# Second-weight loads of layers 1 and 2 ordered behind block 0's gathered rows

## The diff under test

Ahead of the two loads of second weights for blocks 0 and 1, in layers 1 and 2 alone, SyncE also waits until both gathers of block 0 have landed. `s_xb[L][0]` counts 16 for each landed gather of even blocks, and BTT is 2.

```diff
                 else:
                     sp.wait_ge(s_zd, ZD_IN[L])
                     for k in range(2):
                         load_w1(0, k, first[k])
 
                     sp.wait_ge(s_gate, L + 1)
+                    sp.wait_ge(s_xb[L][0], 16 * BTT)
                     for k in range(2):
                         load_w2(0, k, first[k])
```

## What the kernel has to compute

```python
# layer 1; layer 2 is alike, with F = 512 and another router
idx = argmax(x @ Wr + br);  gate = softmax(x @ Wr + br)[idx]
for ei in range(8):
    h = gelu(xf @ W1[ei] + b1[ei])         # 256 -> F = 1024
    y = h @ W2[ei] + b2[ei]                # F -> 256
    out = out + y * (gate * (idx == ei))
x = x + out
```

## Baseline

| what | before |
|---|---|
| time, median of 3 runs | 1232.2 us (1229.84 to 1237.5) |
| span of the profiled execution | 1227.9 us (the profile gives no other time of this execution) |
| TensorE busy (matmul) | 1072.2 us, 87% |
| VectorE busy | 930.8 us, 76% |
| ScalarE busy | 639.8 us, 52% |
| GpSimd busy | 505.0 us, 41% |
| mean DMA rate over the span | 156 GB/s |
| DMA rate 734 to 741 us / 908 to 915 us | 335 / 379 GB/s |
| TensorE's granted clock in these two stretches | 0.50 / 0.50 |
| chain of waits: TensorE / VectorE / DMA | 71% / 13% / 6% |
| loads `scratch<-in_L_w` of 1024 KB, issue to landing (median) | 5.0 us |
| loads `z_tok<-in_L_w` of 1024 KB, issue to landing (median) | 7.0 us |

### Its profile

The page is one execution under the profiler, slowest core; times in us unless marked ns, Lnnn a source line. Parts: engine busy times, 40 slices in busy tenths (PEclk is TensorE's granted clock), DMA queues, the critical chain, the costliest instruction groups (busy, mean ns, idle before and its releaser), DMA issues.

```text
span 1227.9 us, 25728 instructions
## 1 busy us (share of the span) xinstructions
PE 1072.2 (87%) x7824; PEld 1000.5 (81%) x7824; DVE 930.8 (76%) x1607; ACT 639.8 (52%) x1358; POOL 505.0 (41%) x345
## 2 busy tenths in 40 slices
PE   5689876999999999999996747999768968789896
PEld 4478766999999999999995547999658956678785
DVE  6766796788888888888884966877548965867695
ACT  3334325677676776767753335765247725323221
POOL 5000004787887888888752014552026730000000
PEclk9799887999999999999997668999879988989899
DMA  7300136677778677777843136673356864030202
GB/s 195 108 18 4 53 105 236 199 227 235 230 227 256 208 250 231 222 246 222 248 81 86 35 120 245 234 254 91 101 189 208 259 191 137 1 100 23 91 14 69
DMA packets 82620, 191.90 MB, mean 156 GB/s; under 512 B 16882, under 2 KB 57602, under 8 KB 70274
## 3 DMA queue, kind: packets, MB, share of 16 engines
q1 hardware_dynamic: 60642, 151.01, 36.2%
q0 software_dynamic: 21920, 40.21, 13.3%
HBM read 158.01 MB, written 33.18 MB: 156 GB/s over the span
## 4 chain that ended last, share of the span: by engine, by line
PE 71%; DVE 13%; DMA 6%; issue 5%; ACT 2%; SPq 1%; POOL 0%; DVEq 0%; POOLq 0%; ACTq 0%
PE ps L816 22%; PE ps L817 22%; PE ps L818 22%; PE ps L945 2%; DVE hidden_lo L1765 2%; PE ps L828 1%; DMA w_raw<-z_rows,slot_rows 1%; DMA z_tok<-in_L_w 1%; DMA y_rows<-w_raw,slot_rows 1%; DVE featA_lo L1765 1%; DVE w_lo L1765 1%; DMA z_tok<-y_rows 1%; DVE featB_lo L1765 1%; DVE x_tok L2106 1%; DVE z_tok L2502 1%
## 5 line engine op out<-in xcount | busy, mean ns | idle before, releaser
L1508 ACT ACTIVATE hidden_f<-ps,b_block 128x256 f32<-128x256 f32 x432 | 222.2, 514 | 171.9 <-PE ps L818 169.1
L706 POOL DMA_INDIRECT x_tok<-z_gate_rows,slot_rows x76 | 208.4, 2742 | 235.0 <-DVE slot_rows L1940 159.8
L1509 ACT ACTIVATE hidden_hi<-ps,b_block 128x256 fp32r<-128x256 f32 x432 | 224.2, 519 | 0.0
L1765 DVE TENSOR_TENSOR hidden_lo<-hidden_f,hidden_hi 128x512 fp32r<-128x512 f32 x284 | 183.7, 691 | 30.5 <-ACT hidden_hi L1509 16.1
L816 PE MATMUL ps<-w_hi,featA_hi 128*128 128x256 f32 (+1 forms) x628 | 180.4, 287 | 8.4 <-DVE featA_lo L1765 3.5
L818 PE MATMUL ps<-w_hi,featA_lo 128*128 128x256 f32 (+1 forms) x628 | 179.7, 286 | 0.0
L817 PE MATMUL ps<-w_lo,featA_hi 128*128 128x256 f32 (+1 forms) x628 | 179.6, 286 | 0.0
L816 PE MATMUL ps<-featB_hi,hidden_hi 128*128 128x256 f32 x616 | 176.1, 286 | 3.4 <-DVE hidden_lo L1765 3.4
L817 PE MATMUL ps<-featB_lo,hidden_hi 128*128 128x256 f32 x616 | 173.9, 282 | 0.0
L818 PE MATMUL ps<-featB_hi,hidden_lo 128*128 128x256 f32 x616 | 172.6, 280 | 0.0
L734 POOL DMA_INDIRECT x_rows<-w_raw,slot_rows x76 | 126.2, 1661 | 36.2 <-issue 21.9
(11 more groups left out here) (478 smaller groups left out, 2920.3 us busy)
## 6 DMA issues: line engine op xcount, KB each, us to landing
scratch<-in_L_w SPq DMA_DIRECT2D x48, 1024.0 KB, 5.0
z_tok<-in_L_w SPq DMA_DIRECT2D x29, 1024.0 KB, 7.0
x_tok<-in_L_w SPq DMA_DIRECT2D x19, 1024.0 KB, 4.9
b_block<-in_L_ffn_b POOLq DMA_DIRECT2D x60, 128.0 KB, 3.9
z_tok<-y_rows SPq DMA_DIRECT2D x12, 512.0 KB, 5.6
z_tok<-in_L_w SPq DMA_DIRECT2D x12, 512.0 KB, 5.2
scratch<-in_L_w SPq DMA_DIRECT2D x12, 512.0 KB, 4.7
z_rows<-z_tok SPq DMA_DIRECT2D x8, 512.0 KB, 2.9
```

The lines of the kernel that those rows point to most:

```text
L706: gp.indirect_dma_start(XBL[L][:, k, tt, :], None, ZD if L else ZD0, bass.IndirectOffsetOnAxis(ap=TOK[:, q * BTT + tt:q * BTT + tt + 1], a ...
L1508: act.activation(HF[:, f // 2, part], ps, func, bias=b1)
L1509: act.activation(HTh[:, k, f // 2, part], ps, func, bias=b1).then_inc(s_hhi[L], 1)
L1765: return nc.vector.tensor_tensor(out, full, hi.bitcast(F32), ALU.subtract)
```

## Expected

TensorE's wait for block 0's gathered rows, slowed by sharing the DMA engines, was taken to bound the heads of layers 1 and 2. 1232.2 - 3.2 - 2.5 = 1226.5 us, range 1220 to 1234.

## On the chip

Run time stayed within half a per cent, down by 0.39%.

The changed kernel took 1225.46 us (median of 7 runs, 1222.35 to 1229.04) against 1231.72 us for the kernel before, timed beside it (7 runs). By the ratio, 0.9961 with a 95% interval of 0.9943 to 0.9978, that is 4.8 us less, between 2.7 and 7.0; the two medians stand 6.3 us apart. The profiled execution took 1225.25 us, with a span of 1223.6 us (1227.9 before).

The account below looks back on a forecast made before the run.

Parts of the forecast that it names:

- The gathers' terms: Block 0's last gather, heads of layers 1 and 2: faster without second-weight loads beside it, by 3.2 and 2.5 us.
- The second weights' slack: VectorE's first use of the delayed second weights, layers 1 and 2: 12 and 9 us available, such loads landing in 5 to 7.
- The step that failed: Next first-weight load, behind the second weights in SyncE's order: moves about 1 us later, covered by its use near 750 us.
- layer 1 shifts whole: Behind block 0's gather, layer 1 runs as a chain of the same work, expected to keep the whole gain.
- The sum: Whole kernel: 1232.2 us less 3.2 in layer 1 and 2.5 in layer 2, giving 1226.5 us.
- the layer 1 term: Layer 1, block 0's last gather: falls from 6.63 to about 3.4 us, gaining 3.2 us, at most 4.0.
- the layer 2 term: Layer 2, block 0's last gather: gains an estimated 2.5 us, as first weights issued 1 us ahead still share.
- The slower case: Each layer: delayed second weights land some 5 us after VectorE wants them, gain lost, 1237 us; slower by over 1% 0.04.

## Afterwards

### Why the prediction came out as it did

**The main cause.** The prediction was that the kernel would gain about 5.7 us because block 0's gathers stop sharing the DMA engines with the second-weight loads. The changed kernel was faster by a ratio of 0.9961 (0.9943 to 0.9978), 4.8 us, and in a second timing by 0.9975 (0.9957 to 0.9993), 3.1 us. The cause is shown for the gathers: when the second weights wait for the rows, the last gather takes 2.65 us instead of 6.63 in layer 1 and 3.62 instead of 6.96 in layer 2. With a wait in its place that was already satisfied, the gathers took 6.42 and 6.63 us again and the ratio was 1.0006 (0.9989 to 1.0023). The gathers run on the software queue and the weight loads on SyncE's hardware queue; in layer 1 the same rows land 4 us sooner when 2 MB less is in flight, so the two queues share what carries them. The Trainium skill, "DMA: Bandwidth & Descriptors", section "Queues, rings and completion order", says that each DMA engine takes turns between the queues that have work, packet by packet. The trace agrees as far as the sharing goes, with 6.63 us beside the loads and 2.65 without; turns by the packet are not seen in it.

**The gathers' terms** were near: 3.2 us foreseen in layer 1 and 4.0 gained when TensorE first transposes the rows, 2.5 foreseen in layer 2 and 2.8 gained, in the traces of the kernel before and the changed one.

**The second weights' slack** held, as foreseen: VectorE's first casts of them, at 747.96 and 919.00 us, have no idle time before them.

**The step that failed** is that the next first-weight load "moves about 1 us later, which its use near 750 us also covers", and with it that layer 1 shifts whole. In the kernel before, that load (block 2's first weights) landed 13.3 us after layer 1's slot list, which the gathers read, was written (list at 732.40 us, load issued at 737.27, 8.4 us on its way). In the changed kernel it was issued at 736.76 us, right behind 2 MB of second weights on the same queue, and landed 12.47 us later, at 749.2: 19.0 us after the list (730.24), so 5.7 us later and not 1. Of these, 1.7 us are a later issue and 4.1 us a longer way, for which the prediction had no term. ScalarE wanted it at 747.9 and waited 1.39 us; TensorE, waiting for ScalarE, stood still for 2.84 us instead of 1.19, and then ran at a granted clock of 0.67 instead of 1.00 in the 4 us from 754 us, that is partly at 1.2 instead of 2.4 GHz. Of 3.8 us gained at TensorE's first transposes of gathered rows in layer 1 (means over the traces with and without the wait there) 1.1 were left three blocks later. With the wait kept and this load issued ahead of block 1's second weights, ScalarE's wait and the fall of the clock were gone, and 3.3 us were left in layer 1 in both traces; so the late load is shown as the cause of the loss. How the loss divides between the longer wait (2.84 less 1.19, 1.65 us) and the clock was not tried apart; the clock's share is about 1.7 us as an estimate (granted 0.91 and 0.67 in the 4 us from 750 and from 754, so 0.09 and 0.33 of 4 us each). In time, that order stood at 0.9960 beside the changed kernel's 0.9975 on one chip, but at 0.9964 against 0.9961 when the two were timed apart; the intervals overlap, so a shorter whole time is not shown.

**The sum.** At the blocks where the traces were compared, the changed kernel keeps 1.1 us in layer 1 and 2.2 us in layer 2, 3.3 us together, where 5.7 were foreseen: the layer 1 term is too large by 2.1 us, the layer 2 term about right there. The measured 1225.46 us came about 1 us below the forecast 1226.5 all the same, and that is in part luck: this timing stood above the 3.3 us of the traces, by 1.5 us in its ratio and by 3.0 us in its medians (1231.72 less 1225.46). Both timings' intervals contain 3.3 us. Part of the difference may lie behind layer 2, where nothing was changed and both traces of the changed kernel are over 2 us shorter than all others (218.1 and 217.8 us against 220.3 to 221.8); the cause of that, and which of the two timings is nearer the truth, stay open. The wait in layer 1 alone gave a ratio of 0.9998 (0.9984 to 1.0013) and in layer 2 alone 0.9984 (0.9966 to 1.0003): the order of sizes is that of the traces, but neither interval excludes 1.

**The slower case** named in the prediction, the second weights landing too late for VectorE, did not happen; what landed late was the load behind them.

### What to carry to other kernels

When a load is held back so that a more urgent transfer runs alone, look at what stands behind it in the same queue and ask when that is wanted: the price is paid there, not by the load that was moved. Order the held loads by the time of their first use (here the next block's first weights before the other block's second weights), or the engine that waits for the last of them can give the gain back, here with TensorE's clock on top. For changes of a few us, measure from a common event just ahead of the change to a common event behind it, in several traces; the whole span carries more scatter than effect.

### What was not expected of the hardware

- In layer 1, gathers of 128 rows of 1 KB took 2.65 to 2.77 us where the second weights waited for them, and 6.42 to 6.63 us beside these 2 MB of loads. A 1 MB load issued about 2 us after 2 MB on the same queue took 12.35 to 12.62 us in three traces; issued 3.2 us after them, in the kernel before, it took 8.4.
- After TensorE had waited 2.61 to 3.04 us (three traces with the late load), its granted clock fell, to a mean of 0.65 to 0.69 over the 4 us that began 2 us after the wait; after waits of 1.19 to 1.38 us at the same place (the other five traces) it stayed at 1.00.
- Stretches that no edit touches scattered by as much as the effect or more: the slot list of layer 1 was written between 727.81 and 732.46 us in the eight traces, and the stretch from the middle of layer 2 (950.18 us in the kernel before) to its end (1007.10) took 56.9 us there, and 58.5 to 61.3 us in the other seven traces, with and without the wait. Read against that one trace, layer 2 seems to lose its gain.
